# Pacing the loads of the adjacency tiles by the masks made from them

## What was changed

GpSimd issues the loads of tiles 0, 1 and 2 as before. Ahead of each further tile t it waits until VectorE has made the mask of tile t - 3 (`s_mask` counts them). What GpSimd issues after the tiles comes behind these waits.

```diff
@@ -691,6 +691,8 @@
             pool.wait_ge(s_wq, 16 * KC)
             pool.wait_ge(s_wk, 16 * KC)
             for t in range(T):
+                if t >= 3:
+                    pool.wait_ge(s_mask, t - 2)
                 pool.dma_start(mask_rows[:, t, :], adj[t * P:(t + 1) * P, :]).then_inc(s_adj[t], 16)
             pool.wait_ge(s_zero_in, 2)
             pool.dma_start(sorted_d.rearrange("(j p) d -> p j d", p=P),
```

## The program it belongs to

```python
x = x + gnn(layernorm(x), adj, Wks, Wqs, Wvs, Wo)       # 8 heads of 64
x = x + ffn(layernorm(x)[None], ...)[0]                 # 8 heads of 32, then 8 experts, top 1

def gnn(nodes, adj, Wks, Wqs, Wvs, Wo):
    adj = maximum(adj, eye(2048))
    keys, queries, values = (einsum('nj,hjk->hnk', nodes, W) for W in (Wks, Wqs, Wvs))
    atts = einsum('hqk,hmk->hqm', queries, keys) / 8 - 1e16 * (1 - adj)
    return einsum('hqm,hmk,hko->qo', softmax(atts), values, Wo)
```

## Where the time went without the edit

| what | us |
|---|---|
| median of 3 runs | 1690.99 |
| lowest and highest | 1687.29, 1691.24 |
| the profiled execution's own time | 1690.79 |
| its span in the trace | 1689.0 |
| TensorE busy | 1459.6 |
| VectorE busy | 1089.6 |
| GpSimd busy | 997.8 |
| ScalarE busy | 947.0 |

### Profiler output for the unedited kernel

One profiled execution on the slowest core, in us unless ns is written; L12 is line 12 of the kernel. 1 busy time (PEld: TensorE's weight loads), 2 busy tenths in 40 slices (PEclk: granted clock), 3 DMA queues, 4 the chain that ended last, 5 costly groups with the idle time before them and its releaser, 6 DMA issues. The chain is left out here.

```text
span 1689.0 us, 32783 instructions
## 1 busy us (share of the span) xinstructions
PE 1459.6 (86%) x12526; PEld 673.7 (40%) x12527; DVE 1089.6 (65%) x2278; ACT 947.0 (56%) x1130; POOL 997.8 (59%) x526
## 2 busy tenths in 40 slices
PE   5588799999999999999866899999999874629996
PEld 2243344443444444434531233333333222527775
DVE  5366577776777677623527788888888619725553
ACT  2244688888888888894210166666666660103332
POOL 2000388878888887794571177776776788242332
PEclk9799999999999999999876699999999997559999
DMA  9933302021120202020582002120211025131110
GB/s 218 283 107 108 80 7 57 8 57 32 38 57 7 57 7 57 2 94 7 172 264 69 7 9 45 33 45 14 45 33 27 14 60 130 50 97 47 55 44 11
DMA packets 92040, 107.95 MB, mean 64 GB/s; under 512 B 50572, under 2 KB 69966, under 8 KB 91184
## 3 DMA queue, kind: packets, MB, share of 16 engines
q1 hardware_dynamic: 66112, 60.32, 13.6%
q0 software_dynamic: 19088, 38.72, 9.7%
q10 hardware_dynamic: 6688, 6.82, 1.2%
HBM read 83.17 MB, written 33.86 MB: 69 GB/s over the span
## 5 line engine op out<-in xcount | busy, mean ns | idle before, releaser
L714 POOL TENSOR_TENSOR arena<-arena 128x1024 f32<-128x1024 f32 x208 | 492.0, 2365 | 264.6 <-ACT arena L924 238.0
L761 POOL TENSOR_TENSOR arena<-arena 128x1024 f32<-128x1024 f32 x128 | 302.8, 2381 | 184.7 <-ACT arena L872 171.5
L1133 PE MATMUL ps<-arena 128*64 128x512 f16 (+1 forms) x3072 | 387.9, 383 | 19.8 <-DVE amax L1524 14.3
L1524 DVE CUSTOM_DVE_ANT_0 arena<-ps,arena 128x512 bf16<-128x512 f32 x512 | 341.0, 691 | 90.9 <-PE ps L1133 90.2
L872 ACT ACTIVATE arena<-ps 128x1024 f32<-128x1024 f32 x256 | 261.5, 1025 | 214.5 <-PE ps L1035 208.0
L1638 DVE TENSOR_REDUCE amax<-ps 128x1 f32<-128x512 f32 x512 | 331.8, 685 | 60.8 <-PE ps L1035 56.6
L1035 PE MATMUL ps<-arena 96*32 96x512 f16 (+1 forms) x4096 | 302.8, 399 | 41.7 <-DVE amax L1638 33.6
L1133 PEld LDWEIGHTS ps<-arena 128*64 128x64 f16 (+1 forms) x3072 | 171.7, 109 | 315.9 <-issue 134.9
L924 ACT ACTIVATE arena<-ps 128x1024 f32<-128x1024 f32 x256 | 261.2, 1020 | 64.3 <-PE ps L1133 58.3
L902 ACT ACTIVATE ps<-arena 128x1024 f32<-128x1024 uint8 x258 | 265.1, 1028 | 10.8 <-PE ps L1183 2.7
L1232 PE MATMUL ps<-arena 128*64 128x512 f32 x1024 | 265.3, 597 | 4.4 <-ACT arena L924 4.1
(11 more groups left out here) (158 smaller groups left out, 1480.4 us busy)
## 6 DMA issues: line engine op xcount, KB each, us to landing
arena<-in_L_ffn_W POOLq DMA_DIRECT2D x32, 512.0 KB, 4.5
arena<-in_adj POOLq DMA_DIRECT2D x16, 512.0 KB, 20.5
arena<-gnn_q SPq DMA_DIRECT2D x21, 256.0 KB, 4.9
gnn_q<-arena SPq DMA_DIRECT2D x16, 256.0 KB, 6.9
gnn_k<-arena SPq DMA_DIRECT2D x16, 256.0 KB, 4.5
gnn_v<-arena ACTq DMA_DIRECT2D x16, 256.0 KB, 4.4
arena<-gnn_v SPq DMA_DIRECT2D x8, 512.0 KB, 6.0
arena<-in_L_ffn_W POOLq DMA_DIRECT2D x16, 256.0 KB, 4.5
```

Of the source, the lines that this page charges most:

```text
L714: pool.tensor_tensor(total, first, A.p[:, n % RING, :], ALU.add).then_inc(A.s.summed, 1)
L761: pool.tensor_tensor(F.sum[:, qp, g // 2 % 2, :], tiles[0], tiles[1], ALU.add).then_inc(F.s.summed, 1)
L1133: m = pe.matmul(bank[c:c + A.dim, :], weights[:, c:c + A.dim], moving, start=start, stop=stop, skip_group_check=onto)
L1524: nc.vector.tensor_tensor_reduce(out=A.junk[:, u % 2, :], in0=bank, in1=mask_rows[:, qt, mb * BLOCK:(mb + 1) * BLOCK], scale=1.0, scalar=- ...
```

## Forecast, written ahead of the run

The first stage, where the change acts, was taken as bounded by the DMA engines. Terms: 1691 - 12.5 (copies) - 1 (clock) + 1 (late store) = 1678.5 us, stated as 1678 us, range 1671 to 1686.

## Measured

The edit hardly moved the run time (-0.41%).

The changed kernel takes 1684.15 us (median; 1681.64 to 1686.31) against 1690.95 us (1687.29 to 1695.32): ratio 0.9959, 95% interval 0.9946 to 0.9971. The gain is 6.8 us, and the interval puts it between about 5 and 9 us. The profiled execution has a span of 1683.9 us, against 1689.0 us.

The account below looks back on a forecast made before the run.

Parts of the forecast that it names:

- The main cause: First stage: sixteen tile loads issued by 24.1 us delay head 0's copies, ScalarE waits 20.51 us; gain 12 to 13 us.
- The landing of the copies: Head 0's last copies: 5 to 6 us beside tile 3 and key stores, ScalarE on at about 48 to 49 us.
- The late store of the unused rows: End of first stage: the 2.97 MB store moves from 24 to about 145 us, behind the last tile; charged 1 us.
- The clock term: First stage: clock 0.67 in the idle stretch and 0.90 behind it, giving back about 1 us more.
- The rival: Sixteen steps: tiles land after masks are wanted, 1.5 us more each; about 1702 us with late store; slower 0.04.
- the 18 us of the prediction: First-stage steps: 5 to 8 us each, so three are some 18 us; a lone tile needs perhaps 6 to 8.

## Review

### Why the prediction was right in direction and too high in gain

It said 1678 us (1671 to 1686), faster; 1684.15 us was measured, inside the range, with 6.8 us of the expected 13 us.

**The main cause held.** The kernel became faster because ScalarE's wait for the copies of head 0 became 10.3 us shorter; some 3 us of that were lost again ahead of the attention, and 6.8 us were measured. The prediction said that the sixteen tile loads, all issued by 24 us, hold back the small copies of head 0, and that the copies' wait is on the path. ScalarE's wait for them fell from 20.51 to 10.26 us, TensorE went on 9.77 us earlier, and the steps behind it took 121.8 us against 121.7 us. The wait is where the gain comes from: when tiles 3 and 4 were both held back until the second mask, so that no tile ran beside the copies, it fell again, to 7.60 us, and the kernel took 1677.98 us (of the 6.2 us under the changed kernel, 3.0 us are there at the first scores).

The Trainium skill, page "DMA: Bandwidth & Descriptors", section "Issuing engines are not separate DMA queues", says that DMAs of the scalar, sync and GpSimd engines run on the same 16 DMA engines and interleave. The traces agree: GpSimd's tiles made SyncE's copies late, and with tile 3 away from them ScalarE's wait for them was 2.7 us shorter.

**The landing of the copies was mis-sized.** The prediction let ScalarE go on at 48 to 49 us; it was 51.19 us. The forecast took the 43.03 us at which the last copy had been issued and 5 to 6 us for its landing, worked out from the 3.5 to 4.0 us of one 256 KB DMA in a quiet stage. Both parts were too small. The last copies left SyncE at 44.37 us, 1.35 us later than before: 0.48 us because they were ready later in this trace (41.75, not 41.27 us), and 0.87 us because their issue took longer. And ScalarE went on 6.8 us after that. Together that is the 2.7 us by which 51.19 misses 48.5 us. Three copies, four query stores and three more copies come one behind another from 34.8 us on. Windows of the changed kernel, and the issues from 34 to 52 us:

```profile
28.00:36.00 8.00, 8.00 (x20) 3.29 (x19) 2.92 (x5) 2.98 (x5) 0.00 (x0) 1.00 0.00 0
36.00:44.00 8.00, 8.00 (x26) 3.22 (x25) 3.44 (x6) 1.79 (x3) 0.53 (x1) 1.00 0.95 232
```

```profile
arena<-arena SPq DMA_DIRECT2D x6, 256.0 KB, 4.8
...
arena<-in_adj POOLq DMA_DIRECT2D x1, 512.0 KB, 8.0
```

The DMA engines are idle until about 36 us and then full from the kernel's own copies and stores; tile 3, issued at 42.88 us, comes on top. With tiles 3 and 4 held back the last copies left SyncE as late (44.31 us), but ScalarE went on 3.85 us later, at 48.16 us: the slowest of the six copies landed in 5.2 us instead of 7.6. So beside tile 3 the copies landed about 3 us later, where the prediction had added 1 to 2 us for the tile and the stores together. No run took the stores away as well, so what they cost alone is not shown.

**The late store of the unused rows was mis-sized.** The prediction saw that this 2,967 KB store moves from 24 us behind the last tile and charged 1 us. It cost 3.0 us. The value stores took 8.0 us instead of 4.1 (the last one 8.3 instead of 2.0), the load of the values waits for all of them, and the attention's first scores wait for that load: TensorE's gap there went from 5.34 to 8.36 us. With the store moved into the attention the gap was 5.34 us and the kernel took 1679.53 us; in the old kernel with only this store made late, the gap was 8.13 us, though the total, 1692.59 us, did not rise clear of noise. The last value store was still in flight some 6 us after the 2,967 KB store had landed, beside loads of keys and queries that had slipped behind it; how much of the 3.0 us came by way of those loads no run separates. The prediction took its price from the DMA share of the stretch, 0.60; what mattered was a chain of small stores and one load at its end.

**The clock term was wrong.** 1 us was credited because the granted clock was 0.67 in the idle stretch and 0.90 behind it. A shorter idle stretch did not save it: TensorE stood 16.48 us before and 6.23 us with the change, and the clock was down at 0.50 (1.2 GHz) when work came back in either case.

```profile
62.00:64.00 2.00, 1.57 (x2) 0.84 (x3) 1.97 (x5) 2.00 (x4) 0.00 (x0) 0.50 1.02 268
64.00:66.00 2.00, 2.00 (x4) 0.87 (x3) 0.43 (x1) 0.41 (x2) 0.00 (x0) 0.63 1.05 281
```

```profile
52.00:54.00 2.00, 1.34 (x2) 0.83 (x3) 1.97 (x5) 2.00 (x4) 0.00 (x0) 0.50 0.96 336
54.00:56.00 2.00, 2.00 (x3) 0.68 (x3) 0.66 (x1) 0.59 (x2) 0.53 (x1) 0.50 0.38 142
```

The first fence is the kernel before, the second the changed one: both start again at half clock, at 62.43 and 52.66 us. The full clock (1.00, 2.4 GHz) stands in the windows from 66 and from 56 us on, and TensorE's eight matmuls of the restart took 5.20 and 5.34 us.

**The rival did not come.** It was that paced tiles land after their masks are wanted. A tile took 7.9 us to land in the median, and its mask was due some 25 us after its issue (the tiles were issued 8.6 us apart in the median, so three steps were some 25 us and not the 18 us of the prediction). The steps kept their length.

The sum in the traces: 9.8 us from the copies, 3.0 us lost ahead of the attention, nothing from the clock, 6.7 us. The prediction had 12.5, 1 and 1 us for these three; all three were off to the same side, by 2.7, 2.0 and 1 us. The medians gave 6.8 us, with an interval of about 5 to 9 us.

### What to carry to other kernels

Keep bulk loads away from a small transfer that an engine waits for, but only while it runs: here one wait, that held all later tiles back until the copies had landed, did better (1676.65 us) than thirteen paced ones (1684.15 us). It kept tile 3 away from the copies and let the store of the unused rows go out at 59 us, long before the values. When a wait is put into an engine's program, look at everything that this engine issues behind it; here a store that was charged with 1 us moved by 126 us and cost 3.0 us. And a latency measured for one quiet transfer is a floor: a quiet 256 KB took 3.5 to 4.0 us, the slowest of the six copies 5.2 us among the kernel's own stores and 7.6 us with one tile beside them.

### What the hardware showed beyond that

SyncE's issues of DMAs became longer when the flood was taken away. The four query stores from 36 us on took 2.57 us to issue in the old kernel, with the DMA engines full of GpSimd's tiles, and 4.87 us in the changed one; the copies took 0.59 us each in the median before (at most 0.60) and 0.69 us after (at most 0.96). With tile 3 kept away the last three copies took 2.93 us to issue, against 2.62 us in the changed kernel and 1.75 us in the old one, so tile 3 is not the cause. Why an issue takes longer when the engines are free to take that queue's own transfers was not tested.
